# A GNN on one core: x on a queue of its own, variances later in the key stage, h made in groups of four tiles

### Which function is being tuned?

```
h = maximum(layernorm(x), 0)                     # x: 3125 x 64, f32
# layer 0: mean over the edges (103125, sorted by dst) of h[src] + edge_attr, then a perceptron
agg = segment_sum(h[src] + edge_attr, dst) / maximum(deg, 1)
x = x + mlp((1 + eps) * h + agg)                 # two linear layers, each batchnorm and relu
h = maximum(layernorm(x), 0)
x = x + three Chebyshev convolutions (K = 6) of h over the same edges
...
```

### Which lines change?

The load of x is issued by SyncE as its first instruction, ahead of and beside the edge lists on ScalarE's queue, where it had come last. The variances, which VectorE made after the second piece of keys, come after the fourth, and the count over the first four pieces comes after the fifth. ScalarE takes the root just ahead of the last digits. In the count stage the relu and the upper and lower parts are made by chunks of four tiles: ScalarE makes chunks 0 to 4 in the five groups of tile 0, and chunks 5 and 6 (tiles 20 to 24) behind the first two moves of tile 1; VectorE makes the lower parts behind its groups of tile 1, and TensorE waits for each chunk ahead of its sums.

```
     @block.sync
+        sp.dma_start(tiles3(b.xa[:, :], D), A.x.rearrange("(i p) c -> p i c", p=T)).then_inc(x_in, 16)
         sp.wait_ge(key_made, 1)
...
     @block.scalar
-        act.dma_start(tiles3(b.xa[:, :], D), A.x.rearrange("(i p) c -> p i c", p=T)).then_inc(x_in, 16)
...
-        layernorm_root(nc, act, s, b, b.sta, var_a, std_a)
         for j in range(NB):
+            if j == NB - 1:
+                layernorm_root(nc, act, s, b, b.sta, var_a, std_a)
...
     @block.vector
-            if j == 1:
+            if j == NB - 2:
                 dve.wait_ge(squared, G)
                 nc.vector.tensor_reduce(var, tiles3(b.sqa[:, :], D), AX.X, ALU.add).then_inc(var_a, 1)
-            if j == NB - 2:
-                count(0, NB - 1, 0)
+        count(0, NB - 1, 0)
         count(NB - 1, NB, 1)
...
-def upper_parts(nc, s, b, act, hw):
+def upper_parts(nc, s, b, act, hw, n):
+    k0, kn = s.chunks[n]
+    relu_tiles(nc, s, b, act, hw, range(k0, k0 + kn))
+    act.wait_ge(hw.h_made, k0 + kn)
...
-def lower_parts(nc, s, b, dve, hw):
+def lower_parts(nc, s, b, dve, hw, n):
+    k0, kn = s.chunks[n]
+    dve.wait_ge(hw.upper_made, n + 1)
...
 # count stage, GpSimd
-    pool.wait_ge(hw.lower_made, 1)
+    pool.wait_ge(hw.lower_made, s.NCH)
     pool.wait_ge(hw.h_stored, 16)
...
 # VectorE, tile(): behind each group g
-            if g == 0 and not joins and odd:
-                lower_parts(nc, s, b, dve, hw)
+            if not joins and odd:
+                for n in chunks_at(g, s.NCH):
+                    lower_parts(nc, s, b, dve, hw, n)
...
 # TensorE, next_tile()
             for n in chunks_at(g, s.NCH):
+                if odd:
+                    pe.wait_ge(hw.lower_made, n + 1)
                 sum_and_turn(nc, s, b, pe, j, n, q)
...
-    pe.wait_ge(hw.lower_made, 1)
...
 # ScalarE, next_tile() and tile 0
             move_group(j + 1, 1 - odd, g)
+            if isinstance(j, int) and j == 0 and NG + g < s.NCH:
+                upper_parts(nc, s, b, act, hw, NG + g)
...
         move_group(0, 0, g)
-        relu_tiles(nc, s, b, act, hw, chunks_at(g, G))
-    upper_parts(nc, s, b, act, hw)
+        upper_parts(nc, s, b, act, hw, g)
```

More of the change, by code:

```diff
@@ L465, in relu_tiles @@
                              scale=b.sta[:, 3 * s.G + i:3 * s.G + i + 1]).then_inc(hw.h_made, 1)
-def upper_parts(nc, s, b, act, hw):
-    act.wait_ge(hw.h_made, s.G)
-    nc.scalar.activation(tiles3(b.hs[:, :], s.HW)[:, :, 0:s.D], tiles3(b.xca[:, :], s.D), ACT.Copy,
-                         scale=HSCALE).then_inc(hw.upper_made, 1)
-def lower_parts(nc, s, b, dve, hw):
[L477 to L480, removed]
+def upper_parts(nc, s, b, act, hw, n):
+    k0, kn = s.chunks[n]
+    relu_tiles(nc, s, b, act, hw, range(k0, k0 + kn))
+    act.wait_ge(hw.h_made, k0 + kn)
+    nc.scalar.activation(tiles3(b.hs[:, :], s.HW)[:, k0:k0 + kn, 0:s.D], tiles3(b.xca[:, :], s.D)[:, k0:k0 + kn], ACT.Copy,
+                         scale=HSCALE).then_inc(hw.upper_made, 1)
+def lower_parts(nc, s, b, dve, hw, n):
+    k0, kn = s.chunks[n]
+    dve.wait_ge(hw.upper_made, n + 1)
+    hs3 = tiles3(b.hs[:, :], s.HW)[:, k0:k0 + kn]
+    nc.vector.scalar_tensor_tensor(hs3[:, :, s.D:2 * s.D], tiles3(b.xca[:, :], s.D)[:, k0:k0 + kn], HSCALE, hs3[:, :, 0:s.D],
+                                   ALU.mult, ALU.subtract).then_inc(hw.lower_made, 1)
 def store_h(s, b, sp, hw):
@@ L925, in vector @@
     def vector(dve):
-        lower_parts(nc, s, b, dve, hw)
+        for n in range(s.NCH):
+            lower_parts(nc, s, b, dve, hw, n)
         chain = Chain(dve, q.dve_own)
@@ L996, in tensor @@
         pe.sem_inc(q.feats_used, 1)
-        pe.wait_ge(hw.lower_made, 1)
+        pe.wait_ge(hw.lower_made, s.NCH)
         steps(pe, Step(add, before=open_tile, after=close_tile))
@@ L1001, in scalar @@
     def scalar(act):
-        relu_tiles(nc, s, b, act, hw, range(G))
-        upper_parts(nc, s, b, act, hw)
+        for n in range(s.NCH):
+            upper_parts(nc, s, b, act, hw, n)
         start_counts(act, q)
```

### What did one profiled run look like?

How to read it: one execution, slowest core, us unless ns; L and a number is a source line. 1 busy time by engine, 2 the same in 40 slices (tenths; PEclk the granted TensorE clock), 3 DMA queues, 4 the chain that set the end, 5 groups by cost and what they waited for, 6 DMA issues and landing times.

```text
span 947.7 us, 24324 instructions
## 1 busy us (share of the span) xinstructions
PE 848.4 (90%) x8837; PEld 534.8 (56%) x8837; DVE 683.1 (72%) x1624; ACT 307.9 (32%) x715; POOL 72.1 (8%) x139
## 2 busy tenths in 40 slices
PE   2367888888887889999999999999999999999997
PEld 1157777777777465455455554554555545555554
DVE  7859999999994476667667766666667666676664
ACT  1565767677675633111111122111101211111111
POOL 2212212122210200000000000000000000000000
PEclk9988999999999567999999999999999999999999
DMA  4443545454451300000000000000000000000001
GB/s 115 128 119 122 169 127 169 137 157 152 141 167 40 64 1 3 0 2 1 1 1 1 1 1 1 1 1 1 1 1 1 1 1 1 1 1 1 1 6 29
DMA packets 29861, 44.25 MB, mean 47 GB/s; under 512 B 15875, under 2 KB 16031, under 8 KB 29798
## 3 DMA queue, kind: packets, MB, share of 16 engines
q1 hardware_dynamic: 22200, 39.88, 13.3%
q0 software_dynamic: 4224, 1.90, 1.5%
q10 hardware_dynamic: 3374, 1.63, 0.7%
HBM read 41.26 MB, written 2.12 MB: 46 GB/s over the span
## 4 chain that ended last, share of the span: by engine, by line
PE 60%; DVE 1%; ACT 1%; issue 1%
PE ps L1338 52%; PE ps L1321 4%; PE ps L1356 3%; PE ps L1024 1%; DVE sum L1534 1%; ACT other L1457 0%; ACT hN L1444 0%; ACT bB L1444 0%; DVE ua L1594 0%; DVE ua L1572 0%; DVE hc L1597 0%; ACT hTp L1432 0%
## 5 line engine op out<-in xcount | busy, mean ns | idle before, releaser
L1338 PE MATMUL ps<-C,vs 125*128 125x500 f16 (+1 forms) x2625 | 515.8, 352 | 0.0
L1338 PEld LDWEIGHTS ps<-C,vs 125*128 125x128 f16 x2625 | 240.0, 98 | 239.1 <-issue 1.6
L1457 ACT ACTIVATE other<-ps 64x250 f32<-64x250 f32 (+1 forms) x195 | 71.4, 366 | 428.5 <-PE ps L1338 427.4
L688 DVE TENSOR_TENSOR hot<-digits,iotas 128x2560 f16<-128x2560 f16 x125 | 185.0, 1482 | 8.8 <-PE ps L757 7.1
L1534 DVE TENSOR_TENSOR sum<-ps,other 64x250 f32<-64x250 f32 (+1 forms) x195 | 78.9, 405 | 124.7 <-ACT other L1457 122.8
L757 PE MATMUL ps<-hot 128*128 128x125 f16 x1250 | 98.5, 225 | 36.6 <-DVE hot L688 29.4
L808 ACT ACTIVATE C<-ps 125x625 f32 (+1 forms) x125 | 89.9, 719 | 66.4 <-PE ps L757 65.0
L757 PEld LDWEIGHTS ps<-hot 128*128 128x128 f16 x1250 | 78.8, 100 | 49.2 <-issue 24.5
L536 ACT ACTIVATE C<-ps 125x500 f32 (+3 forms) x175 | 88.7, 540 | 16.6 <-PE ps L516 16.2
L510 PE MATMUL ps<-hs,C 125*128 125x129 f16 x625 | 71.3, 225 | 15.3 <-ACT stageh L543 15.3
L1572 DVE TENSOR_TENSOR ua<-ps,gv 125x256 f32<-125x256 f32 (+1 forms) x105 | 41.2, 392 | 36.5 <-PE ps L1356 36.1
(11 more groups left out here) (188 smaller groups left out, 618.7 us busy)
## 6 DMA issues: line engine op xcount, KB each, us to landing
fx<-in_edge_attr_dram SPq DMA_DIRECT2D x50, 352.0 KB, 3.6
fx<-in_edge_attr_dram SPq DMA_DIRECT2D x25, 384.0 KB, 3.8
fx<-in_edge_attr_dram SPq DMA_DIRECT2D x25, 320.0 KB, 3.6
dk<-in_dst_dram POOLq DMA_DIRECT2D x50, 5.5 KB, 3.3
xa<-in_x_dram ACTq DMA_DIRECT2D x1, 781.2 KB
h_dram<-xca SPq DMA_DIRECT2D x1, 781.2 KB
hin<-h_dram SPq DMA_DIRECT2D x1, 781.2 KB
hc<-in_x_dram SPq DMA_DIRECT2D x1, 781.2 KB
```

The costliest lines, as they stand in the source:

```text
L688: return nc.vector.tensor_tensor(nc_to, digit.unsqueeze(3).broadcast_to([P, blocks, 2, P, HALF]), both_iotas.unsqueeze(1).broadcast_to([P, ...
L1338: last = nc.tensor.matmul(ps[:, at:at + kn * T], source[:, k * 2 * D:(k + 1) * 2 * D], b.C[:, k * s.NP + k0 * T:k * s.NP + (k0 + kn) * T], ...
L1457: last = nc.scalar.activation(other[n % 2][to_row:to_row + D, 0:w], ps[row:row + D, at + k * T:at + k * T + w], ACT.Copy)
```

### How long did it take before?

| | |
|---|---|
| time, median of 3 runs | 950.46 us (949.54 to 950.63) |
| the profiled execution | 949.4 us, its span 947.7 us |
| key stage | 0 to about 38 us |
| tiles 0, 1 and 2 of the count stage | VectorE starts on them at about 39, 56 and 72 us |
| share of the span busy | TensorE 90%, VectorE 72%, ScalarE 32%, GpSimd 8% |

### Did it help?

The kernel now needs 0.71% more time.

The changed kernel takes 957.38 us (median of 4 runs, 956.36 to 958.11), the kernel before 950.55 us beside it: a ratio of 1.0071 (95% interval 1.0058 to 1.0083), slower by 6.8 us. The profiled execution took 956.79 us with a span of 955.3 us, 7.6 us more than before.

What follows compares the result with a forecast made beforehand. VectorE was taken to pace the key stage, and the chain from h's end through its store to tile 2's targets to be on the path. +3.8 us and -2 us gave +1.8 us: 952.2 us, range 949.0 to 955.0.

Steps and rivals of the forecast that it cites:

- the right side: Whole kernel: slower by over 0.2% was given chance 0.47, within 0.2% 0.36, faster by over 0.2% 0.17.
- the later end of h: Count stage: the last five relus move behind two moves of tile 1, so h is complete at about 58.2 us, 3.8 us later.
- the count stage was to start 2 us earlier: Key stage: VectorE's idles of 4.45 us go, less a gather wait and x's cost, so the count stage starts about 2 us earlier.
- Both deductions: Key stage: of the 4.45 us, some 2 us become a wait for the gather, and x costs the edge lists up to 1 us.
- The price that x takes from the edge lists: Key stage: x shares the transfer engines with the edge lists, priced at up to 1 us.
- the first piece of keys: Key stage: worked on at 21.26 us without a wait, estimated to land little before that, so some 2 us become a wait.
- VectorE's 6.20 us wait for the upper parts of h: Count stage: this wait, TensorE's too, was to go, and tile 1 to run some 6 us sooner.
- what tile 1 won turns into a longer wait for the targets: Count stage: tile 2 doesn't wait for tile 1, so the 6 us won there become a longer wait for dk.
- The shift: From tile 2 on, the stage was to run at its old pace and keep the shift, +1.8 us.
- the sum: Whole kernel: +3.8 us for the store's chain and -2 us for the key stage, giving +1.8 us.

### Why was the prediction wrong?

The forecast was 952.2 us, in 949.0 to 955.0 us; the kernel takes 957.38 us, 6.8 us more than before. Slower was the right side: the later end of h was forecast, the loss in the key stage was not.

**Main cause.** Two delays stand one behind the other on the chain that releases tile 2 of the count stage. The load of x, issued first, makes the edge lists late, and the key stage ends 3.5 us later in the profiled execution. Then the last five relus stand behind two moves of tile 1, and h is complete another 4.0 us later, so its store, GpSimd's wait for the store and tile 2's targets are all late. VectorE gets those targets at 79.19 us instead of 71.99 us, 7.2 us of a span that grew by 7.6 us. With the key stage's part alone the kernel took 952.20 us, 0.27% more than before; with x put back behind the lists and the rest kept it took 953.83 us, 0.39% more. The two add up to 0.66%, against 0.71%; each of them is known to about 0.13%.

**The step that failed: the count stage was to start 2 us earlier.** It starts 3.48 us later, and it was the one term with the wrong sign. VectorE's two idle times in the key stage, 4.45 us for x and for the squares, were to go, less some 2 us of waiting for the gathered keys and up to 1 us for x beside the edge lists. Both deductions were too small.

- The price that x takes from the edge lists was put at up to 1 us. The first reduction of the list of targets started at 9.21 us instead of 6.26 us, 2.95 us later. With x back behind the lists it started at 6.28 us, and the count stage at 39.22 us instead of 42.91 us. That x was on a queue of its own did not keep it apart from the lists. The Trainium skill says so in "DMA: Bandwidth & Descriptors", section "Issuing engines are not separate DMA queues": transfers issued from several engines run on the same 16 DMA engines and interleave. The 2.95 us agree with it.
- Of the 4.45 us of freed idle time all but 0.24 us were lost again: VectorE waited 4.21 us for gathered keys. GpSimd issues the gathers when the row numbers are made, and not when x is there; the count stage started 24.03 us behind the row numbers, exactly as before, so the key stage kept nothing. The prediction thought only of the first piece of keys. The three behind it came late as well, since the load of edge features runs beside the gathers. That load waits for a result that VectorE makes behind the mean of x: without the wait for x it was issued 3.4 us behind the row numbers instead of 5.7 us, and the gathers took a median of 6.2 us to land instead of 4.9 us. With that load held until the keys had landed they took 4.1 us, VectorE waited for the first piece alone (1.80 us), and the count stage started 3.3 us earlier, 2.8 us of it gained behind the row numbers.

**The steps that held.** VectorE's 6.20 us wait for the upper parts of h went, though tile 1 won less than the 6 us forecast: its last one-hots ended 23.3 us behind the start of the stage instead of 27.2 us, 3.9 us sooner, with a new wait of 1.87 us for TensorE in it. This size is in no term of the sum. h was forecast 3.8 us later from the order of ScalarE's work, and came 4.0 us later against the start of its stage. The store took 9.16 us (9.15 us before) and the targets 8.12 us behind it (8.43 us). GpSimd also waits for the last of the seven lower parts, but that one ended at 64.77 us, and the store released GpSimd at 71.07 us. With all relus back in tile 0 and the upper and lower parts still made by chunks, the targets came at 74.57 us instead of 79.19 us (1.1 us of it from an earlier start of the stage in that execution) and the time was 953.34 us. That what tile 1 won turns into a longer wait for the targets also held: the wait was 13.02 us instead of 5.38 us, 3.9 us of the growth from tile 1's earlier end and 3.7 us from the later targets, both against the start of the stage. With tile 2's targets loaded ahead of GpSimd's wait, the kernel took 947.55 us, 9.8 us less than the changed kernel. The shift also stayed, as forecast: the perceptron stage began 7.46 us later, and its own length was unchanged (27.61 us between two marks, 27.65 us before). So the sum had the right terms, and with +3.5 us in place of -2 us for the key stage it would have read +7.3 us.

### What carries over to other kernels?

Here a transfer issued first made a list issued beside it usable 2.95 us later; before a load is moved ahead, look for what the critical engine waits for first, and whether the load shares the transfer engines with that. A wait that goes can also set another transfer off sooner, into the way of one that counts: here the edge features beside the gathers. When work moves behind other work, look at who waits for its last piece, not its first: here one store of all of h, and behind it loads that had nothing to do with h, set the start of the next tile. An idle time that vanishes in one row has to be looked for in the rows behind it; here the next wait took 4.21 of 4.45 us.

### What did the runs show of the hardware that was not expected?

**The clock's return differs between profiled executions.** In the perceptron stage TensorE's granted clock is at 0.50 (1.2 GHz) from its start; it fell at the end of the count stage, where TensorE was busy for 1.51 of 2.50 us and then idle, and stayed there while the rows give TensorE as fully busy. Stretches of the kernel before (stretch, length, busy time and number of instructions on TensorE, its weight loads, VectorE, ScalarE and GpSimd, granted clock, DMA share, GB/s), first the one in which the clock falls and the idle one, then the one in which it returns:

```profile
304.14:306.64 2.50, 1.51 (x58) 1.42 (x54) 0.00 (x0) 0.00 (x0) 0.00 (x0) 0.53 0.32 99
306.64:309.14 2.50, 0.00 (x0) 0.00 (x0) 0.15 (x1) 0.00 (x0) 0.20 (x1) 0.50 0.00 0
...
324.14:326.64 2.50, 2.50 (x48) 1.64 (x45) 0.00 (x0) 2.47 (x4) 0.00 (x0) 0.50 0.40 91
326.64:329.14 2.50, 1.95 (x3) 0.23 (x1) 0.00 (x0) 2.50 (x5) 0.00 (x0) 0.69 0.40 91
```

The same view of the changed kernel with the load of edge features held until the keys were gathered, whose stage begins 3.82 us later:

```profile
330.46:332.96 2.50, 2.25 (x3) 0.23 (x1) 0.00 (x0) 2.50 (x5) 0.00 (x0) 0.50 0.40 91
...
335.46:337.96 2.50, 2.50 (x5) 0.58 (x3) 0.67 (x1) 1.33 (x2) 0.00 (x0) 0.50 0.00 0
337.96:340.46 2.50, 2.48 (x8) 0.98 (x7) 1.49 (x3) 1.61 (x4) 0.00 (x0) 0.94 0.00 0
```

Timeline of VectorE, the stage's first instruction and the one that begins its last part, before and with the edge features held:

```profile
309.14 2.66 DVE L1194 SCALAR_TENSOR_TENSOR hc<-hin,ep,agg 125x256 f32<-125x256 f32 x7
...
336.79 1.73 DVE L1207 TENSOR_REDUCE omega<-ps 125x6 f32<-125x384 f32 x3
```

```profile
312.96 2.66 DVE L1203 SCALAR_TENSOR_TENSOR hc<-hin,ep,agg 125x256 f32<-125x256 f32 x7
...
342.68 1.73 DVE L1216 TENSOR_REDUCE omega<-ps 125x6 f32<-125x384 f32 x3
```

The clock returns in the stretch that begins 17.5 us after the stage's first instruction before, and 25.0 us after it here. Between the two marks lie 27.65 us before and 29.72 us here, 2.1 us more, in a stage that is the same in both kernels. It is as much as a third of the effect under study; with x put back behind the lists the profiled execution lost 1.9 us in the same way. Why the clock returns later in these two, no run here shows.

**x moves slowly.** In the changed kernel x's transfer is nearly alone from 11.00 to 13.50 us:

```profile
11.00:13.50 2.50, 0.00 (x0) 0.00 (x0) 2.04 (x6) 0.00 (x0) 0.14 (x1) 1.00 0.40 91
```

It runs at 91 GB/s with 0.40 of the transfer engines busy; x has 125 rows. In the kernel before, the same 0.40 and 91 GB/s stand in the rows from 324.14 to 329.14 us above, where x is loaded once more. The store of h, 781.2 KB in 9.16 us, comes to 87 GB/s, but there other loads ran beside it. The Trainium skill, "DMA: Bandwidth & Descriptors", section "Why a DMA increments its semaphore by 16 and not by 1", states that a transfer is spread over the largest number of engines, at most 16, that divides the slowest dimension on both sides; for 125 rows that would be 5 of 16, a share of 0.31 by an estimate from that page. The measured 0.40 lies above it, and it is the figure to go by; which engines were busy no row here shows.
